# A vision tower with product-key experts: the up matrix by 32 indirect transfers of GpSimd, the high parts of the down matrix on ScalarE

**Trace summary.** One profiled execution on the slowest core, in us unless ns is written; L12 is line 12 of the kernel. 1 busy time (PEld: TensorE's weight loads), 2 busy tenths in 40 slices (PEclk: granted clock), 3 DMA queues, 4 the chain that ended last, 5 costly groups with the idle time before them and its releaser, 6 DMA issues.

```text
span 241.2 us, 5796 instructions
## 1 busy us (share of the span) xinstructions
PE 226.4 (94%) x2384; PEld 197.1 (82%) x2384; DVE 184.8 (77%) x489; ACT 81.5 (34%) x155; POOL 65.3 (27%) x78
## 2 busy tenths in 40 slices
PE   8997986789878999999999999999999999999995
PEld 3995766668654899999999999878788898898895
DVE  3967697868885199999899999779999889865710
ACT  4802046344465532323327544820011123513000
POOL 5025074114444983523333640410000000000000
PEclk9999999999999999999999999999999999999999
DMA  7990000230103046163044510300000000000000
GB/s 233 392 321 2 1 0 3 49 127 26 33 26 105 10 140 212 50 212 88 3 139 138 183 66 4 103 0 3 0 24 3 0 24 0 3 23 3 0 24 14
DMA packets 14810, 16.80 MB, mean 70 GB/s; under 512 B 848, under 2 KB 13248, under 8 KB 14784
## 3 DMA queue, kind: packets, MB, share of 16 engines
q1 hardware_dynamic: 13776, 15.44, 20.2%
q10 hardware_dynamic: 1008, 0.99, 1.2%
HBM read 15.22 MB, written 1.21 MB: 68 GB/s over the span
## 4 chain that ended last, share of the span: by engine, by line
PE 85%; DVE 9%; ACT 2%; issue 2%; POOL 1%; DVEq 0%
PE ps L1270 22%; PE ps L1325 18%; PE ps L1243 5%; PE ps L1350 4%; PE ps L1296 4%; PE ps L1129 4%; PE ps L1043 3%; PE ps L1327 3%; PE ps L1079 3%; PE ps L1328 2%; PE ps L1329 2%; PE ps L1230 2%; PE ps L1054 2%; PE ps L1202 2%; DVE stats L636 1%
## 5 line engine op out<-in xcount | busy, mean ns | idle before, releaser
L1325 PE MATMUL ps<-ue,big 128*128 128x256 f32 x192 | 44.5, 385 | 0.1
L1325 PEld LDWEIGHTS ps<-ue,big 128*128 128x128 f32 x192 | 35.5, 190 | 5.3 <-issue 0.5
L1270 PE MATMUL ps<-hn_hi,de_hi 128*128 128x296 f32 x128 | 38.7, 302 | 0.0
L1270 PE MATMUL ps<-hn_lo,de_hi 128*128 128x296 f32 x128 | 38.5, 300 | 0.0
L1270 PE MATMUL ps<-hn_hi,de_lo 128*128 128x296 f32 x128 | 38.3, 299 | 0.0
L595 ACT ACTIVATE big<-ps 128x592 f32<-128x592 f32 x32 | 21.1, 666 | 38.0 <-PE ps L1270 37.9
L991 DVE TENSOR_TENSOR big<-ps,big 128x1024 f32<-128x1024 f32 (+1 forms) x19 | 22.7, 1197 | 6.2 <-PE ps L1350 3.7
L1270 PEld LDWEIGHTS ps<-hn_hi,de_hi 128*128 128x128 f32 x128 | 24.1, 188 | 1.7 <-issue 1.3
L1270 PEld LDWEIGHTS ps<-hn_hi,de_lo 128*128 128x128 f32 x128 | 24.2, 189 | 0.0
L612 ACT CAST sil_r<-big 128x512 fp32r<-128x512 f32 (+1 forms) x11 | 6.6, 600 | 51.9 <-DVE big L991 51.9
L1270 PEld LDWEIGHTS ps<-hn_lo,de_hi 128*128 128x128 f32 x128 | 24.0, 188 | 0.0
(11 more groups left out here) (161 smaller groups left out, 485.0 us busy)
## 6 DMA issues: line engine op xcount, KB each, us to landing
de<-in_down_t SPq DMA_DIRECT2D x16, 256.0 KB, 2.9
ue<-in_up_e SPq DMA_DIRECT2D x4, 1024.0 KB, 5.8
big<-in_patches SPq DMA_DIRECT2D x6, 296.0 KB, 5.1
big<-in_w_tok ACTq DMA_DIRECT2D x6, 128.0 KB, 5.3
big<-in_w_qkv SPq DMA_DIRECT2D x1, 768.0 KB, 8.5
h_scratch<-big SPq DMA_DIRECT2D x5, 111.0 KB
downT<-in_wdown_t SPq DMA_DIRECT2D x1, 512.0 KB, 10.1
slots<-in_gate_t SPq DMA_DIRECT2D x1, 512.0 KB, 3.8
```

What stands on the lines that cost most here:

```text
L1270: last = mm(ps[:, dense_bank(e) + a, 0:HALF], half[:, (e // 2) % SPLITS, k, own], src[:, k, a * HALF:(a + 1) * HALF], start=(n == 0), stop ...
L1325: last = mm(acc, sil[:, e, own], ue[:, e, :], start=False, stop=(e == EX - 1))
```

**Timings so far.**

| what | before |
|---|---|
| median of 3 runs | 242.78 us (242.66 to 243.39) |
| profiled execution, its own time | 243.07 us |
| its span | 241.2 us |
| PE busy | 226.4 us, 94% of the span |
| PEld busy | 197.1 us, 82% |
| DVE busy | 184.8 us, 77% |
| ACT busy | 81.5 us, 34% |
| POOL busy | 65.3 us, 27% |
| chain that ended last | PE 85%, DVE 9%, ACT 2%, issue 2%, POOL 1% |
| mean DMA rate | 70 GB/s |

**Computes.**

```python
q = (hidden_states @ w_queries.T).reshape(b, t, 2, h, n)
sim = jnp.einsum('btphn,hkpn->pbthk', q, keys)
sx, ix = jax.lax.top_k(sim[0], k)
sy, iy = jax.lax.top_k(sim[1], k)
all_scores = (sx[..., :, None] + sy[..., None, :]).reshape(b, t, h, k * k)
all_idx = (ix[..., :, None] * nk + iy[..., None, :]).reshape(b, t, h, k * k)
scores, pos = jax.lax.top_k(all_scores, k)
indices = jnp.take_along_axis(all_idx, pos, axis=-1)
de = down_embed[indices]
ue = up_embed[indices]
ew = jnp.einsum('btd,bthkd->bthk', hidden_states, de)
ew = jax.nn.silu(ew) * jax.nn.softmax(scores, axis=-1)
experts_states = jnp.einsum('bthk,bthkd->btd', ew, ue)
mlp = jax.nn.silu(hidden_states @ w_gate.T) * (hidden_states @ w_up.T) @ w_down.T
return mlp + experts_states
```

**Change tried.**

`up_e` is read by 32 indirect transfers issued by GpSimd, each of 128 rows of 1 KB, with the row numbers in a table `row_no` that GpSimd fills at the start. They stand in GpSimd's program in groups of 8, 4, 4, 4, 6 and 6, the first behind the rests of the gate and up weights, the others behind the rests (`de_lo`) of three, three, three, two and one pairs. The four 1 MB transfers of the sync queue are gone. ScalarE now writes `de_hi`: four pairs before the keys are spread, one after each of the first four copies of transposed probabilities in attention, and eight after named SiLUs. There are four raw buffers instead of two and eight split pairs instead of four. GpSimd does the first four rests before it spreads keys. The descriptor scratch is set to 1024.

```diff
@@ -51,7 +51,11 @@
 ROUND_BANKS = (0, 6, 2)
 GATED = 16
 EXP_AT = 18
-SPLITS = 4
+SPLITS = 8
+RAW = 4
+CAST_AFTER = {4: 8, 5: 9, 6: 10, 8: 11, 9: 12, 11: 13, 13: 14, 15: 15}
+GATHERS = (8, 12, 16, 20, 26, 32)
+PHASES = ((4, 7), (7, 10), (10, 13), (13, 15), (15, 16))
 EARLY_Q = 4 * ROWS
 FIRST = TT // ROUND
 SPLIT_E = EX // 2
@@ -131,7 +135,7 @@
         resid = rows[:, :].rearrange("p (j d) -> p j d", j=TILES)
         actT = sb("actT", [128, IC, T])
         dense_base = nc.sbuf_base
-        de = sb("de", [128, 2, DC, 256])
+        de = sb("de", [128, RAW, DC, 256])
         de_hi = sb("de_hi", [128, SPLITS, DC, 256], F32R)
         de_lo = sb("de_lo", [128, SPLITS, DC, 256], F32R)
         gate_hi = sb("gate_hi", [128, DC, INTER], F32R)
@@ -259,6 +263,7 @@
         eqx = sb("eqx", [128, ROUND // 2, EX, 2], F16)
         wsel = sb("wsel", [128, TILES, TT // 2, 2, QL, 2], F16)
         spare = sb("spare", [128, 2], F16)
+        row_no = sb("row_no", [128, EX], U32)
         fin = xn
         idle = oneh[:, 0:2, :].rearrange("p i c -> p (i c)")
 
@@ -288,13 +293,14 @@
         ld_wtok = [sem(f"ld_wtok{k}") for k in range(KC_TOK)]
         tok_hi, tok_lo = sem("tok_hi"), sem("tok_lo")
         ld_qkv, ld_wo, ld_nat, ld_ue = sem("ld_qkv"), sem("ld_wo"), sem("ld_nat"), sem("ld_ue")
-        ld_de = [sem("ld_de0"), sem("ld_de1")]
+        ld_de = [sem(f"ld_de{i}") for i in range(RAW)]
+        de_top = sem("de_top")
         ld_res, st_h = sem("ld_res"), sem("st_h")
         st_out = [sem("st_out0"), sem("st_out1")]
         var_ready, rstd_ready = sem("var_ready"), sem("rstd_ready")
         dve_chain, pool_chain = sem("dve_chain"), sem("pool_chain")
         s_const, s_zero, s_idle = sem("s_const"), sem("s_zero"), sem("s_idle")
-        first_hi = sem("first_hi")
+        first_hi, row_ready = sem("first_hi"), sem("row_ready")
         ld_gate, ld_upw, ld_down = sem("ld_gate"), sem("ld_upw"), sem("ld_down")
         act_gated, gated_lo = sem("act_gated"), sem("gated_lo")
         pe_emb, xn_ready, pe_xn, xnT_ready = sem("pe_emb"), sem("xn_ready"), sem("pe_xn"), sem("xnT_ready")
@@ -325,10 +331,10 @@
         NG = len(GROUPS)
         NG_BANKS = 6
 
-        def load_experts(queue, e2, slot):
-            queue.dma_start(de[:, slot, :, :],
+        def load_experts(queue, e2):
+            queue.dma_start(de[:, e2 % RAW, :, :],
                             down_t[:, e2 * 256:(e2 + 1) * 256].rearrange("(k p) n -> p k n", p=128)
-                            ).then_inc(ld_de[slot], 16)
+                            ).then_inc(ld_de[e2 % RAW], 16)
 
         block = ctx.enter_context(nc.Block())
 
@@ -343,32 +349,24 @@
             sp.dma_start(wo[:, :, :], w_o.rearrange("(k p) n -> p k n", p=128)).then_inc(ld_wo, 16)
             sp.dma_start(wqT, wq_t.rearrange("(k p) n -> p k n", p=128)).then_inc(ld_nat, 16)
             sp.dma_start(keys2, keys_pairs.rearrange("a p n -> p a n")).then_inc(ld_nat, 16)
-            for e2 in range(2):
-                load_experts(sp, e2, e2)
+            for e2 in range(RAW):
+                load_experts(sp, e2)
             sp.dma_start(downT[:, :, :], wdown_t.rearrange("(c p) n -> p c n", p=128)).then_inc(ld_down, 16)
 
             sp.wait_ge(pe_v, B // 2)
             sp.dma_start(gate_raw, gate_t.rearrange("(k p) n -> p k n", p=128)).then_inc(ld_gate, 16)
             sp.dma_start(up_raw, up_t.rearrange("(k p) n -> p k n", p=128)).then_inc(ld_upw, 16)
+            for e2 in range(RAW, 2 * RAW):
+                sp.wait_ge(split_ready, e2 - RAW + 1)
+                load_experts(sp, e2)
 
             for gi, (b0, n) in enumerate(GROUPS):
                 sp.wait_ge(h_ready, gi + 1)
                 sp.dma_start(h_dram[b0 * S:(b0 + n) * S, :], h[0:n * S, gi, :]).then_inc(st_h, 16)
 
-            up_v = up_e.rearrange("(e p) n -> p e n", p=128)
-            w = EX // 4
-
-            def load_up(c):
-
-                sp.wait_ge(pe_wo, NG)
-                sp.dma_start(ue[:, c * w:(c + 1) * w, :], up_v[:, c * w:(c + 1) * w, :]).then_inc(ld_ue, 16)
-
-            for e2 in range(2, EX // 2):
-                sp.wait_ge(split_ready, 2 * (e2 - 1))
-                load_experts(sp, e2, e2 % 2)
-                if e2 % 4 == 1:
-                    load_up(e2 // 4 - 1)
-            load_up(3)
+            for e2 in range(2 * RAW, EX // 2):
+                sp.wait_ge(split_ready, e2 - RAW + 1)
+                load_experts(sp, e2)
             sp.wait_ge(st_h, 16 * NG)
             sp.wait_ge(pe_s, EX)
             sp.wait_ge(gu_done, IC)
@@ -384,6 +382,7 @@
 
         @block.gpsimd
         def _(pool):
+            nc.gpsimd.iota(row_no[:, :], [[128, EX]], 0, 1).then_inc(row_ready, 1)
             nc.gpsimd.memset(nhalf[:, :], -0.5).then_inc(pool_chain, 1)
             nc.gpsimd.memset(qpad, 0.0).then_inc(s_zero, 1)
             nc.gpsimd.memset(qT[:, :, (TILES - 1) * 128:TP], 0.0).then_inc(s_zero, 1)
@@ -398,6 +397,15 @@
 
             for gi in range(NG):
                 rstd(gi, gi)
+
+            def down_rest(i):
+
+                pool.wait_ge(de_top, i + 1)
+                nc.gpsimd.tensor_tensor(de_lo[:, i % SPLITS], de[:, i % RAW], de_hi[:, i % SPLITS].bitcast(F32),
+                                        ALU.subtract).then_inc(split_ready, 1)
+
+            for i in range(RAW):
+                down_rest(i)
 
             for a in range(2):
                 pool.wait_ge(kT_ready, a + 1)
@@ -423,24 +431,32 @@
                 nc.gpsimd.tensor_tensor(lo[:, u % 2, :], raw[:, u % 2, :], hi[:, u % 2, :].bitcast(F32),
                                         ALU.subtract).then_inc(gated_lo, 1)
 
-            for i in range(EX // 2):
-                if i == 2:
-
-                    probabilities(0)
-                    for gi in range(NG):
-                        if gi + 1 < NG:
-                            probabilities(gi + 1)
-                        rstd(NG + gi, gi)
-                    pool.wait_ge(hn_ready, NG)
-                    for u in range(2 * DC):
-                        gated_rest(u)
-                pool.wait_ge(ld_de[i % 2], 16 * (i // 2 + 1))
-                if i >= SPLITS:
-                    pool.wait_ge(pe_s, 2 * (i - SPLITS + 1))
-                nc.gpsimd.tensor_copy(de_hi[:, i % SPLITS], de[:, i % 2]).then_inc(split_ready, 1)
-                pool.wait_ge(split_ready, 2 * i + 1)
-                nc.gpsimd.tensor_tensor(de_lo[:, i % SPLITS], de[:, i % 2], de_hi[:, i % SPLITS].bitcast(F32),
-                                        ALU.subtract).then_inc(split_ready, 1)
+            probabilities(0)
+            for gi in range(NG):
+                if gi + 1 < NG:
+                    probabilities(gi + 1)
+                rstd(NG + gi, gi)
+            pool.wait_ge(hn_ready, NG)
+            for u in range(2 * DC):
+                gated_rest(u)
+
+            def gather_rows(x):
+
+                pool.indirect_dma_start(ue[:, x, :], None, up_e, bass.IndirectOffsetOnAxis(row_no[:, x:x + 1], 0)
+                                        ).then_inc(ld_ue, 16)
+
+            pool.wait_ge(pe_wo, NG)
+            pool.wait_ge(row_ready, 1)
+            for x in range(GATHERS[0]):
+                gather_rows(x)
+            for j, (lo, hi) in enumerate(PHASES):
+                pool.wait_ge(pe_sim, j + 1)
+                if j >= 1:
+                    pool.wait_ge(gu_done, j)
+                for i in range(lo, hi):
+                    down_rest(i)
+                for x in range(*GATHERS[j:j + 2]):
+                    gather_rows(x)
 
             pool.wait_ge(g_ready, 1)
             for c in range(POOL_PARTS):
@@ -482,6 +498,14 @@
             for gi in range(NG):
                 xn_copy(gi)
 
+            def down_top(i):
+
+                act.wait_ge(ld_de[i % RAW], 16 * (i // RAW + 1))
+                nc.scalar.copy(de_hi[:, i % SPLITS], de[:, i % RAW]).then_inc(de_top, 1)
+
+            for i in range(RAW):
+                down_top(i)
+
             def gated_copy(u):
 
                 if u == 0:
@@ -545,6 +569,8 @@
                                ).then_inc(pT_ready, 1)
                 if gi >= NG - 2:
                     gated_copy(2 * (gi - NG + 2))
+                else:
+                    down_top(RAW + gi)
                 act.wait_ge(pe_o, gi + 1)
                 if gi >= 2:
                     act.wait_ge(pe_wo, gi - 1)
@@ -593,6 +619,8 @@
                         nc.scalar.activation(ex[:, 0:IC], ex[:, 0:IC], ACT.Exp).then_inc(lg_exp, 1)
                     act.wait_ge(pe_s, e + 1)
                     nc.scalar.activation(halves(sil[:, e, :]), ps[:, dense_bank(e):dense_bank(e) + 2, 0:HALF], ACT.Silu).then_inc(sil_ready, 1)
+                    if e in CAST_AFTER:
+                        down_top(CAST_AFTER[e])
                     e += 1
                 if j < IC:
                     act.wait_ge(pe_gate, j + 1)
@@ -600,7 +628,7 @@
                         act.wait_ge(gu_done, j - 1)
```

(8 more changed lines are left out.)

**Forecast.** The prediction took TensorE to bound the stage where the change acts. To 242.8 us it added 0.8 us for the delayed load of pair 8 and 0.3 us in attention, giving 243.9 us, range 242.0 to 248.0 us.

**Outcome.** New time over old: 1.0251, so slower.

The changed kernel takes 249.41 us (median of 4 runs, 248.52 to 249.85) against 242.72 us (median of 4 runs) before: a ratio of 1.0251, 95% interval 1.0208 to 1.0294. It is slower by 6.7 us. The profiled execution took 248.52 us.

The account below looks back on a forecast made before the run.

Parts of the forecast that it names:

- TensorE bounds the dense stage, and what is taken away is already hidden: Dense stage: TensorE's chain has no gap worth naming; removing the four up-matrix transfers and GpSimd's casts removes nothing from the path.
- Eight issues of 1.3 us delay the load of pair 8, ScalarE is held at its cast, TensorE waits 2.3 us at block 7: Dense stage: load lands about 98.3 us, SiLU of block 5 ends near 99.6, TensorE needs it at 97.3; could cost 2.3 us.
- The likeliest cost of that is 0.8 us, as an issue may be nearer 1.1 us: Dense stage, wait at block 7: nothing at 1.0 us per issue, some 8 us at 2.0; likeliest cost put at 0.8 us.
- Behind that one wait nothing else costs, as later groups have more room: Dense stage: later groups of indirect transfers have more room than the first; no cost was added for them.
- A slip of 0.3 us in attention, where ScalarE's cast of pair 4 waits for its load: Attention: cast stands before the copy at 52.00 us, its load queued; slip up to 0.6 us reaches projection, counted 0.3 us.
- GpSimd leaves VectorE alone while keys are spread: Spreading of keys: early rests move forward; with issues near 1.0 us, the strongest way to the other side, ending at 242.0 us.

**Why the prediction was wrong.**

The prediction was 243.9 us with a range of 242.0 to 248.0 us; measured were 249.41 us. Its direction was right, its size far too small, and the time lies outside the range.

**The main cause.** GpSimd issues eight indirect transfers ahead of the rest of pair 4 (the `de_lo` of the fifth pair of blocks). With the pause before the eighth they take 12.3 us, and that pushes its rests and all that waits for them. The first effect: the load of pair 8 lands at 98.2 us, ScalarE stands 5.0 us at its cast, TensorE waits 3.7 us for the SiLU behind it, and VectorE 4.3 us for ScalarE's copy of the chosen keys. The second effect: more of the rests fall beside VectorE's additions and products on SBUF, and not beside its top-8 searches, and such an addition takes up to 4.38 us instead of 0.42 us. VectorE's stretch from the first key search to its fourth gated product grew from 42.5 to 51.2 us, by 4.3 us of idle waiting for ScalarE's copy and 4.4 us of longer operations; TensorE may start the last 14 blocks of experts, 23.2 us, only behind that product. With four transfers less ahead of that rest, and the four put behind later rests instead, the kernel took 243.44 us, a ratio to the kernel before of 1.0024 (0.9986 to 1.0061) against 1.0251 (1.0208 to 1.0294) for the change. With no indirect transfers at all the dense stage took 72.12 us, as before.

The same account holds in these seven traces. VectorE's stretch is read from its timeline, from the start of the first top-key search to the end of the fourth gated product; the lengthening is the sum of what its operations in it took beyond the shortest of the same operation in any trace, where that is over 0.25 us:

| kernel | stretch | lengthening | its end | end + 23.2 | first one-hot product |
|---|---|---|---|---|---|
| before | 42.5 us | 2.2 us | 126.91 us | 150.1 us | 151.92 us |
| the change | 51.2 us | 5.6 us and 4.3 us idle | 134.09 us | 157.3 us | 157.36 us |
| the change with ScalarE's casts of pairs 8 to 12 one or two SiLUs later | 49.1 us | 8.1 us | 134.75 us | 158.0 us | 158.03 us |
| the same with GpSimd's rests and issues alternating | 49.0 us | 7.4 us and 0.9 us idle | 132.41 us | 155.6 us | 155.69 us |
| the change with a descriptor scratch of 2048 | 47.6 us | 6.2 us | 133.11 us | 156.3 us | 156.37 us |
| the change with four transfers less ahead of the rest of pair 4 | 45.5 us | 4.5 us | 128.49 us | 151.7 us | 151.76 us |
| the change with the up matrix by four transfers of the sync queue | 41.8 us | 0.9 us | 124.59 us | 147.8 us | 150.24 us |

Before the change VectorE had 1.8 us to spare (151.92 - 150.1); the 8.7 us by which its stretch grew, less these, are 6.9 of the 7.0 us that the dense stage lost. In all five kernels with indirect transfers it had none: the dense stage ended within 0.1 us of what its fourth product allowed.

Point by point:

- *TensorE bounds the dense stage, and what is taken away is already hidden.* Right of the kernel before, where TensorE waited for nothing in the stage. With the up matrix by four transfers again and the rest of the change kept, so with GpSimd's casts taken away alone, the dense stage took 72.12 us against 72.14 us before. In the changed kernel it no longer bounded the stage: VectorE's fourth product did.
- *Eight issues of 1.3 us delay the load of pair 8, ScalarE is held at its cast, TensorE waits 2.3 us at block 7.* The chain of waits was right, the issue nearly so (1.25 us). Missing was the pause of 2.4 us before the 8th transfer, which came every seventh with the scratch of 1024 and every 14th with 2048. The SiLU that TensorE needs was still ready at 99.4 us, where 99.6 us had been worked out, but by luck: GpSimd began to issue 1.4 us earlier than assumed and each issue and the load were a little shorter, which made up for the pause. The wait was 3.7 us because TensorE stood at block 7 at 95.8 us and not at 97.3 us, having won 1.5 us in attention.
- *The likeliest cost of that is 0.8 us, as an issue may be nearer 1.1 us.* This step failed. The chain gave 2.3 us from its own numbers, and a hope cut it to a third; with the 2.3 us the sum would have been 245.4 us, still 4.0 us short. Two followers of the wait were left out as well: the granted clock of 0.53 behind it, 1.7 us, and VectorE, which waits for the same ScalarE.
- *Behind that one wait nothing else costs, as later groups have more room.* This step failed, and it is the one that leaves the sum short. Room was looked for on the path of the loads and pairs alone. VectorE, the engine with the second most to do, was never counted, and so neither was what the shifted rests do to it. Before, it was busy for 9.93 us of the 11 us from 114 to 125 us (third figure behind the length) and had 1.8 us to spare in the stage:

```profile
114.00:125.00 11.00, 11.00 (x82) 10.46 (x80) 9.93 (x50) 3.53 (x6) 3.81 (x4) 1.00 0.17 44
```

  With ScalarE's casts moved out of the way, so that TensorE had no wait at block 7, the kernel still took 247.68 us, ratio 1.011 (1.0062 to 1.0157), and TensorE waited 3.0 us for VectorE.
- *A slip of 0.3 us in attention, where ScalarE's cast of pair 4 waits for its load.* Right in kind, and about 0.2 us in size: ScalarE's cast of pair 4 waited 0.98 us for its load, and of 1.7 us won until the first scores 1.54 us were left at the projection (50.86 us instead of 52.40 us).
- *GpSimd leaves VectorE alone while keys are spread.* It stood only as the strongest way to a faster kernel and should have been a term. The four query operations took 1.6 us instead of 3.7 us; 0.5 us of the 1.7 us was there earlier, 1.2 us is this. With the rests put back behind the spreading the four operations took 4.87 us, and the kernel was slower again: 244.91 us, 1.0077 (1.0037 to 1.0116), against 0.9972 (0.9924 to 1.002) with them early.

The balance of the traces: 3.7 us of waiting for ScalarE, 1.7 us of clock and 1.3 us of waiting for VectorE are 6.7 of the 7.0 us that the dense stage grew by; 1.5 us came back ahead of it; 5.4 us are the difference of the spans.

The hold bears on the Trainium skill, SBUF — State Buffer, section "Who interferes with whom": a VectorE instruction with two SBUF inputs contends with a GpSimd instruction that reads SBUF, what they contend for is an exclusive lock, and the order of issue decides who blocks. The traces agree on who contends, with 4.38 us beside three rests against 0.42 us for the same operation before. On the order they agree before the change, where VectorE began 0.12 us ahead of a rest and that rest took 1.46 us instead of 1.28 us. In the changed kernel they differ: by the timelines VectorE's operation had begun 0.3 us ahead of the first rest, during an issue, and was yet the one held, and through three GpSimd instructions, not one. There the measurement decides.

**What to carry to other kernels.**

Before work is put on an engine with idle time, follow what that engine hands to others: a load that starts late, an engine that stops in program order at the consumer of that load, and everything behind it there. Count the slack of the second busiest engine in the stage (here VectorE's 1.8 us), not only that of the bottleneck. In this kernel GpSimd tensor work cost nothing beside VectorE's top-8 searches, most of which read PSUM (none grew by over 0.03 us), and much beside its additions, products and casts on SBUF, so where it stands mattered more than how much of it there is.

**What the runs showed of the hardware that was not expected.**

- Indirect transfers of 128 rows of 1 KB cost GpSimd 1.25 us each, most of them, and it pauses 2.3 to 2.5 us after every seventh with a descriptor scratch of 1024, after every fourteenth with 2048.
- Issues with no rest behind them did not hold VectorE: no operation that met an issue and no tensor operation of GpSimd grew by over 0.25 us. Rests did hold it, and not only operations with two SBUF operands: a cast with one took 4.48 us instead of 0.19 us while three rests ran from 92.81 to 96.59 us.
- An operation of VectorE that began during an issue with a rest right behind it was in some cases held from its start to the end of the run of rests (113.55 to 117.93 us, with rests from 113.86 to 117.64 us). The cast of 0.19 us began 0.63 us ahead of the first rest and was held all the same. In attention, with four rests in a row, VectorE was let in behind each rest. Why one run is passed through and the other not stays open.
- In the traces with ScalarE's later casts and with the scratch of 2048 the granted clock falls in the second half of attention, behind a stretch in which TensorE has gaps (busy for 4.46 of 6.00 us in the first of them). In the trace of the change TensorE was busy for 4.14 us in the same stretch, and the clock stayed at 1.00, so why it falls in one execution and not in another stays open. With the later casts:

```profile
72.00:75.00 3.00, 2.83 (x6) 1.16 (x7) 1.25 (x3) 1.12 (x4) 0.57 (x1) 0.50 0.10 32
75.00:78.00 3.00, 3.00 (x8) 1.50 (x7) 1.54 (x3) 0.56 (x2) 2.05 (x3) 0.59 0.04 13
```

There the dense stage started at 81.03 us instead of 78.24 us. The kernel before shows two groups of times as well: executions with a mean granted clock of 0.986 took 245.5 to 246.3 us, those at 0.999 or 1.000 took 242.4 to 243.5 us. That these, and the other three executions of the changed kernel (0.979), had the same fall is likely, but they were not traced.
